# Criss-cross attention: the row energies of the next batch taken up at another point of each chunk, and one wait of GpSimd left out

## Chip, cores and metric

One Trainium2 chip, one of its cores. The metric is the device time in microseconds of one execution of the kernel; lower is better. Names of engines: TensorE (PE in the profile, PEld its weight loads), VectorE (DVE), ScalarE (ACT), GpSimd (POOL), SyncE (SP, which issues every DMA).

## What is computed

The input x has 8 batches of 512 channels by 96 rows by 96 columns, in float32. Each position attends to its own row and its own column:

```python
q = einsum('oc,bchw->bohw', Wq, x) + bq     # 64 channels
k = einsum('oc,bchw->bohw', Wk, x) + bk     # 64 channels
v = einsum('oc,bchw->bohw', Wv, x) + bv     # 512 channels
energy_H = einsum('bchw,bcgw->bhwg', q, k) - 1e30 * eye(H)
energy_W = einsum('bchw,bchv->bhwv', q, k)
att = softmax(concatenate([energy_H, energy_W], -1), -1)
out_H = einsum('bcgw,bhwg->bchw', v, att[..., :H])
out_W = einsum('bchv,bhwv->bchw', v, att[..., H:])
return gamma * (out_H + out_W) + x
```

## The kernel before

The 96 image rows of a batch are cut into 24 chunks of 4 rows (CHUNKS, ROWS). For each batch b the kernel has a column stage (attention along columns, `attend_column`) and a row stage. In the row stage chunk n has its attention rows added into Y (`attend_row(n+2, r)` on TensorE, `add_row` on VectorE), is split into a rounded high part (`round_y` on ScalarE) and a rest (`low_y` on VectorE, line 772), and is projected with Wv in four parts (`project(n, c)`, line 1134), whose results VectorE adds to x (`finish(n, c)`, line 881), after which the chunk is stored.

Each engine runs its own program, in an order written out by hand, and they meet in semaphores. Within the row stage of batch b, the energies of batch b+1 are computed in between: in the chunks n = A_FIRST..A_LAST = 6..17, two chunks each, a_now[0] and a_now[1], of its row energies; in n = 18..22 its column energies (b_now). The first batch has a prologue and the last one no successor, so this happens seven times.

For one chunk m of the next batch the steps are: `load_xa` (SyncE), `round_x` (ScalarE, line 579), `low_x` (VectorE, line 767), `project_kq` (TensorE, line 1032), `keep_kq` and `round_kq` (ScalarE, lines 595, 602, 603), `low_kq` (GpSimd, lines 496 and 499), `copy_k` (ScalarE, line 608), `split_row_energies` (TensorE, line 1054), `add_energies` (VectorE: twice line 805, once line 808), `row_exponentials` (ScalarE, line 623) and `store_row_energies` (SyncE). Column energies take `gather_q`, `gather_k`, `column_energies` (line 1068), `shift` and so on.

Three PSUM banks serve the attention rows, so `attend_row` for row i waits until `add_row` has emptied the bank of row i-3. `finish(n, c)` frees the projection's bank, two of which alternate. What is waited for in each step stands in the functions below.

Of the kernel before, what the change touches and what calls it, by code (L numbers as in the profile page):

```python
# [61 lines left out]
def criss_cross_attention(nc, x, x_col, x_row, wqk_t, wv_t, bqk, bv, gamma, out):  # L62
# [12 lines left out]
    with ctx:  # L75
# [145 lines left out]
        def past(s, n):  # L221
            return n + START[s]
# [9 lines left out]
        def split_no(a, m):  # L232
            return (a - 1) * CHUNKS + m + 1
# [41 lines left out]
        def _(sp):  # L275
# [84 lines left out]
            def row_stage(b, more):  # L360
                load_xres(b, 0)
                load_p(b, CHUNKS + 4)
                for n in range(CHUNKS):
                    a_now = a_chunks(n) if more else []
                    b_now = b_groups(n) if more else []
                    if n + 1 < CHUNKS:
                        load_xres(b, n + 1)
                    elif more:
                        load_p(b + 1, PRING)
                    if more and n + 2 == A_FIRST:  # L370
                        load_xa(b + 1, 0)
                        load_xa(b + 1, 1)
                    if more and A_FIRST < n <= A_LAST + 1:
                        store_row_energies(b + 1, 2 * (n - A_FIRST) - 2)
                    if a_now and a_now[0] == 0:
                        load_xa(b + 1, 2)
                    if 2 * n + 6 < PIECES:
                        load_xt(b, 1, 2 * n + 6)
                    if n + 5 < CHUNKS:
                        load_p(b, CHUNKS + n + 5)  # L380
                    if more and n == CHUNKS - 2:
                        first_loads(b + 1)
                    if a_now:
                        if a_now[1] + 2 < CHUNKS:
                            load_xa(b + 1, a_now[1] + 2)
                        if a_now[0]:
                            store_row_energies(b + 1, a_now[0] - 1)
                        if a_now[1] + 3 < CHUNKS:
                            load_xa(b + 1, a_now[1] + 3)
                    if b_now and b_now[0] == 0:  # L390
                        store_row_energies(b + 1, CHUNKS - 1)
                    for g in b_now[:3]:
                        store_column_energies(b + 1, g)
                    if n + 1 < CHUNKS:
                        store_out(b, n)
                    else:
                        for c in range(CT - 1 if more else CT):
                            store_last(b, c)
                    if 2 * n + 7 < PIECES:
                        load_xt(b, 1, 2 * n + 7)  # L400
                    for g in b_now[3:]:
                        store_column_energies(b + 1, g)
# [40 lines left out]
        def _(pool):  # L443
# [58 lines left out]
            def row_stage(b, more):  # L502
                scale(b, CHUNKS + 3)
                for n in range(CHUNKS):
# [13 lines left out]
                    if n + 4 < CHUNKS:  # L518
                        scale(b, CHUNKS + n + 4)
                    if a_now:  # L520
                        if n < A_LAST:
                            pool.wait_ge(y_lo_made, past(y_lo_made, (b * CHUNKS + n + 2) * HALVES))
                        low_kq(b + 1, a_now[1], CHUNKS + n + 4)
                    for g in b_now[3:]:
                        if g + 2 < CHUNKS:
# [35 lines left out]
        def _(act):  # L561
# [112 lines left out]
            def row_stage(b, more):  # L674
                round_y(b, 0)
                for n in range(CHUNKS):
# [27 lines left out]
                    elif n + 1 < CHUNKS:  # L704
                        round_y(b, n + 1)
                    if a_now:
                        copy_k(b + 1, a_now[1])
                        if n == A_LAST:
                            gather_q(b + 1, 0)
                        row_exponentials(b + 1, a_now[0])  # L710
                        if n == A_LAST:
                            gather_q(b + 1, 1)
                            row_exponentials(b + 1, a_now[1])
                    for g in b_now[3:]:
                        if g + 2 < CHUNKS:
                            gather_q(b + 1, g + 2)
# [42 lines left out]
        def _(dve):  # L759
# [137 lines left out]
            def row_stage(b, more):  # L897
# [12 lines left out]
                for n in range(CHUNKS):  # L910
# [32 lines left out]
                    if a_now and a_now[1] + 1 < CHUNKS:  # L943
                        low_x(b + 1, a_now[1] + 1)
                    finish(b, n, 2)
                    if b_now:
                        shift(b + 1, CHUNKS + b_now[2])
                        sum_z(b + 1, CHUNKS + b_now[1])
                    if turn_now:
                        turn(b + 1, 0)  # L950
                    if n + 2 < CHUNKS:
# [2 lines left out]
                        add_row(b, n + 2, 0)  # L954
                        low_y(b, n + 1, 1)
                        add_row(b, n + 2, 1)
                        if a_now:
                            add_energies(b + 1, a_now[0])
                    else:
                        if n + 1 < CHUNKS:  # L960
                            low_y(b, n + 1, 0)
# [5 lines left out]
                    if n + 2 < CHUNKS:  # L967
                        add_row(b, n + 2, 2)
                        add_row(b, n + 2, 3)
                    if more and n == A_LAST:  # L970
                        add_energies(b + 1, a_now[1])
                    for g in b_now[4:]:
                        shift(b + 1, CHUNKS + g)
                        sum_z(b + 1, CHUNKS + g - 1)
# [41 lines left out]
        def _(pe):  # L1016
# [41 lines left out]
            def column_energies(a, g):  # L1058
                pe.wait_ge(q_gathered, past(q_gathered, a * CHUNKS + g + 1))
                pe.wait_ge(k_gathered, past(k_gathered, a * CHUNKS + g + 1))  # L1060
                if a and g < 2:
                    pe.wait_ge(e_added, past(e_added, split_no(a, CHUNKS - 1) * 2))
                else:
                    pe.wait_ge(e_shifted, past(e_shifted, shift_no(a, CHUNKS + g - 2)))
                if a and g == 1:
# [80 lines left out]
            def row_stage(b, more):  # L1146
# [5 lines left out]
                for n in range(CHUNKS):  # L1152
# [29 lines left out]
                        attend_row(b, n + 2, 1)  # L1182
                    if b_now:
                        column_energies(b + 1, b_now[3])
                    if n + 2 < CHUNKS:
                        attend_row(b, n + 2, 2)
                        attend_row(b, n + 2, 3)
                    if more and n == A_LAST:
                        split_row_energies(b + 1, a_now[1])
                    for g in b_now[4:]:  # L1190
                        column_energies(b + 1, g)

# [54 lines left out]
```

## Time and profile before

| | |
|---|---|
| median of 3 runs | 3688.54 us (3688.02 to 3688.89) |
| profiled execution | 3688.54 us |
| its span, first to last instruction | 3686.8 us |
| TensorE busy | 3634.3 us, 99% |
| VectorE busy | 2677.8 us, 73% |
| ScalarE busy | 1867.5 us, 51% |
| GpSimd busy | 965.6 us, 26% |
| mean granted TensorE clock | 0.994 |
| one batch (594.1 to 1047.5 us) | 453.4 us |
| one chunk of the row stage, n = 7 to 16 (455.71 to 472.52 us is n = 15) | 16.81 us |

Times in the timelines are microseconds from the start of the span. A busy time is the union of an engine's instructions; matmuls are pipelined, so that each lasts longer than the distance between two of them. "idle before" is how long the engine had nothing to run, and the name behind the arrow is what ended that. "L772" is line 772 of the kernel.

### The profile page before, as it was taken

To read this page: it belongs to the slowest core of one execution; us is meant where nothing else is said; L and a number is where in the kernel's file an instruction comes from. 1 tells how busy PE (TensorE), PEld (TensorE's weight loads), DVE (VectorE), ACT (ScalarE), POOL (GpSimd) and SP (SyncE) were. 2 spreads that over 40 slices of the span, in tenths; PEclk is the share of its full clock that TensorE was granted. 3 is DMA by queue.
4 is the path that set the end of the run, shared out by engine and by line. 5 is a ranking of instruction groups with operands and counts; after the bars stand their busy time and mean duration, and the time that the engine had idled before them with its cause. 6 is when DMAs were issued, how large, how long until landed. Compare 5 with 4: busy or idle time off the path is not lost.

```text
span 3686.8 us, 67894 instructions
## 1 busy us (share of the span) xinstructions
PE 3634.3 (99%) x26296; PEld 3611.4 (98%) x26296; DVE 2677.8 (73%) x4326; ACT 1867.5 (51%) x3647; POOL 965.6 (26%) x1128
## 2 busy tenths in 40 slices
PE   8799999999999999999999999999999999999999
PEld 7799999999999999999999999999999999999999
DVE  7767787677876778767787677866778667786555
ACT  8525764257642676426754267542775427654111
POOL 1412243122431224202242022421224212342000
PEclk9899999999999999999999999999999999999999
DMA  8688868888698876977859787697776978769665
GB/s 273 171 237 259 267 199 244 230 269 261 196 250 238 262 259 195 257 238 260 261 176 269 236 264 256 181 266 242 257 250 199 263 242 258 237 207 256 210 208 181
DMA packets 333966, 874.01 MB, mean 237 GB/s; under 512 B 34640, under 2 KB 186704, under 8 KB 333648
## 3 DMA queue, kind: packets, MB, share of 16 engines
q1 hardware_dynamic: 333648, 869.67, 77.7%
q8 instruction: 211, 3.46, 0.4%
q14 instruction: 107, 0.88, 0.1%
HBM read 661.92 MB, written 207.62 MB: 236 GB/s over the span
## 4 chain that ended last, share of the span: by engine, by line
PE 96%; DVE 2%; issue 0%; DMA 0%; ACT 0%; POOL 0%; SPq 0%; DVEq 0%; ACTq 0%; POOLq 0%
PE bank L1134 44%; PE bank L1101 19%; PE bank L1122 18%; PE bank L1032 10%; PE bank L1068 3%; PE bank L1054 2%; DVE Sy L772 1%; DVE E L793 0%; PE bank L1086 0%; PE bank L1029 0%; PE bank L1042 0%; DMA e_scratch<-E 0%; DVE Y L872 0%; DVE mx_c L788 0%; ACT Sy L650 0%
## 5 line engine op out<-in xcount | busy, mean ns | idle before, releaser
L1134 PE MATMUL bank<-Sy,Wv_hi 128*128 128x384 f32 x6144 | 1588.6, 339 | 3.6 <-DVE Sy L772 3.6
L1134 PEld LDWEIGHTS bank<-Sy,Wv_hi 128*128 128x128 f32 x6144 | 1090.1, 189 | 7.2 <-issue 4.8
L1134 PE MATMUL bank<-Sy,Wv_lo 128*128 128x384 f32 x3072 | 1030.6, 335 | 0.0
L881 DVE SCALAR_TENSOR_TENSOR Y<-bank,bv_sb,Y 128x384 f32<-128x384 f32 x768 | 466.3, 612 | 405.4 <-PE bank L1134 404.4
L1122 PE MATMUL bank<-Pt,XT 128*128 128x96 f32 x6144 | 717.3, 274 | 0.3
L1122 PEld LDWEIGHTS bank<-Pt,XT 128*128 128x128 f32 x6144 | 713.7, 192 | 1.6 <-DVE Y L872 1.5
L1101 PE MATMUL bank<-Pt,XT 128*128 128x96 f32 x6144 | 690.4, 276 | 1.0 <-issue 1.0
L1101 PEld LDWEIGHTS bank<-Pt,XT 128*128 128x128 f32 x6144 | 689.6, 193 | 1.2 <-issue 1.2
L650 ACT ACTIVATE Sy<-Y 128x768 fp32r<-128x768 f32 x384 | 311.9, 838 | 687.1 <-PE bank L1134 649.2
L1134 PEld LDWEIGHTS bank<-Sy,Wv_lo 128*128 128x128 f32 x3072 | 579.0, 188 | 0.0
L477 POOL TENSOR_TENSOR Pe<-Pe,F 128x384 f32<-128x384 f32 x336 | 279.8, 835 | 1076.9 <-DMA Pe<-e_scratch 1041.5
L767 DVE TENSOR_TENSOR Sx<-XA,Sx 128x768 fp32r<-128x768 f32 x348 | 334.3, 964 | 291.1 <-ACT Sx L579 291.1
L637 ACT ACTIVATE Y<-bank 128x384 f32<-128x384 f32 x384 | 327.0, 852 | 416.6 <-PE bank L1101 416.6
L865 DVE COPY Y<-bank 128x384 f32<-128x384 f32 x384 | 317.6, 828 | 200.0 <-PE bank L1101 180.3
L496 POOL TENSOR_TENSOR q_split<-KQ,k_split 64x384 fp32r<-64x384 f32 x168 | 169.3, 1008 | 1051.8 <-DVE Sy L772 553.0
L872 DVE TENSOR_TENSOR Y<-bank,Y 128x384 f32<-128x384 f32 x768 | 400.2, 547 | 9.1 <-PE bank L1122 8.9
L772 DVE TENSOR_TENSOR Sy<-Y,Sy 128x768 fp32r<-128x768 f32 x384 | 380.9, 992 | 5.1 <-ACT Sy L650 5.1
L1032 PE MATMUL bank<-Sx,Wqk_hi 128*128 128x384 f32 x1416 | 368.5, 341 | 10.0 <-DVE Sx L767 10.0
L623 ACT ACTIVATE E<-E,mx_r 96x96 f32<-96x96 f32 x672 | 243.7, 364 | 172.1 <-DVE mx_r L808 171.9
L579 ACT ACTIVATE Sx<-XA 128x768 fp32r<-128x768 f32 x348 | 288.1, 832 | 41.9 <-PE bank L1032 31.5
L1032 PEld LDWEIGHTS bank<-Sx,Wqk_hi 128*128 128x128 f32 x1416 | 250.8, 189 | 10.3 <-issue 10.3
L859 DVE STREAM_TRANSPOSE Pt<-Pe 128x384 f32<-128x384 f32 x336 | 234.9, 699 | 29.4 <-PE bank L1101 4.2
(83 smaller groups left out, 3122.6 us busy)
## 6 DMA issues: line engine op xcount, KB each, us to landing
XT<-in_x_col SPq DMA_DIRECT2D x384, 384.0 KB, 5.7
XT<-in_x_row SPq DMA_DIRECT2D x384, 384.0 KB, 5.9
Y<-in_x SPq DMA_DIRECT2D x192, 768.0 KB, 6.6
out<-Y SPq DMA_DIRECT2D x184, 768.0 KB, 4.4
XA<-in_x SPq DMA_DIRECT2D x180, 768.0 KB, 5.0
e_scratch<-E SPq DMA_DIRECT2D x384, 144.0 KB, 3.0
Pe<-e_scratch SPq DMA_DIRECT2D x336, 144.0 KB, 5.4
XA_first<-in_x SPq DMA_DIRECT2D x12, 768.0 KB, 6.3
```

Source lines behind the costliest of these rows:

```text
L579: nc.scalar.activation(sx(a, m)[:, 0, cts, :], xa(a, m)[:, cts, :], ACT.Copy).then_inc(x_hi_made, 1)
L637: nc.scalar.activation(to, oc_ps[i % CBANKS][:, 0:CT * N].rearrange("p (t n r) -> p t n r", t=CT, r=ROWS), ACT.Copy).then_inc(c_moved_act, 1)
L650: nc.scalar.activation(Sy[:, 0, cts, :], Y[:, n + 1, cts, :], ACT.Copy).then_inc(y_hi_made, 1)
L767: nc.vector.tensor_tensor(sx(a, m)[:, 1, cts, :], xa(a, m)[:, cts, :], sx(a, m)[:, 0, cts, :].bitcast(F32), ALU.subtract).then_inc(x_lo_ma ...
L772: nc.vector.tensor_tensor(Sy[:, 1, halves[h], :], Y[:, n + 1, halves[h], :], Sy[:, 0, halves[h], :].bitcast(F32), ALU.subtract).then_inc(y ...
L865: nc.vector.tensor_copy(to, oc_ps[i % CBANKS][:, 0:CT * N].rearrange("p (t n r) -> p t n r", t=CT, r=ROWS))\
L872: nc.vector.tensor_tensor(at, or_ps[i % RBANKS][:, 0:CT * N].rearrange("p (t n) -> p t n", t=CT), at, ALU.add).then_inc(r_added, 1)
L881: nc.vector.scalar_tensor_tensor(at, proj_ps[c % 2][:, 0:CP], bv_sb[:, c:c + 1], at, op0=ALU.add, op1=ALU.add).then_inc(out_made, 1)
L1032: last = nc.tensor.matmul(ps[:, 0:CP], w[:, ct, :], sx(a, m)[:, lo, ct, :], start=(ct == 0 and n == 0), stop=(ct == CT - 1 and n == 2))
L1101: last = nc.tensor.matmul(oc_ps[i % CBANKS][:, ct * N:(ct + 1) * N], XT[:, j % XRING, u, ct * P:(ct + 1) * P], Pt[:, g % 2, r * N:(r + 1) ...
L1122: last = nc.tensor.matmul(or_ps[i % RBANKS][:, ct * N:(ct + 1) * N], XT[:, j % XRING, u, ct * P:(ct + 1) * P], Pt[:, n % 2, r * N:(r + 1) ...
L1134: last = nc.tensor.matmul(proj_ps[c % 2][:, 0:CP], w[:, ct, at], Sy[:, lo, ct, :], start=(ct == 0 and k == 0), stop=(ct == CT - 1 and k == 2))
```

## The change

Each engine's order in the row stage is edited; no instruction of computation is added or taken away.

- SyncE: the load of x for chunk a_now[0]+2 moves from the end of a chunk (as a_now[1]+3 of the chunk before) to ahead of the XT load; the load for a_now[1]+2 goes behind the store of row energies a_now[0]-1.
- GpSimd: the wait on `y_lo_made` ahead of `low_kq(a_now[1])` is left out.
- ScalarE: `row_exponentials(a_now[0])` goes ahead of `copy_k(a_now[1])`; the order of the two gathers of q at n = 17 changes.
- VectorE: `add_energies(a_now[0])` goes from behind `add_row(n+2, 1)` to ahead of `finish(n, 3)`; at n = 17 `add_energies(a_now[1])` goes ahead of `add_row(n+2, 2)`.
- TensorE: at n = 17 the last `split_row_energies` goes ahead of attention rows 2 and 3; the first two `column_energies` wait for the exponentials of the last row chunk instead of for its addition.

```diff
@@ -372,8 +372,8 @@
                         load_xa(b + 1, 1)
                     if more and A_FIRST < n <= A_LAST + 1:
                         store_row_energies(b + 1, 2 * (n - A_FIRST) - 2)
-                    if a_now and a_now[0] == 0:
-                        load_xa(b + 1, 2)
+                    if a_now and a_now[0] + 2 < CHUNKS:
+                        load_xa(b + 1, a_now[0] + 2)
                     if 2 * n + 6 < PIECES:
                         load_xt(b, 1, 2 * n + 6)
                     if n + 5 < CHUNKS:
@@ -381,12 +381,10 @@
                     if more and n == CHUNKS - 2:
                         first_loads(b + 1)
                     if a_now:
+                        if a_now[0]:
+                            store_row_energies(b + 1, a_now[0] - 1)
                         if a_now[1] + 2 < CHUNKS:
                             load_xa(b + 1, a_now[1] + 2)
-                        if a_now[0]:
-                            store_row_energies(b + 1, a_now[0] - 1)
-                        if a_now[1] + 3 < CHUNKS:
-                            load_xa(b + 1, a_now[1] + 3)
                     if b_now and b_now[0] == 0:
                         store_row_energies(b + 1, CHUNKS - 1)
                     for g in b_now[:3]:
@@ -518,8 +516,6 @@
                     if n + 4 < CHUNKS:
                         scale(b, CHUNKS + n + 4)
                     if a_now:
-                        if n < A_LAST:
-                            pool.wait_ge(y_lo_made, past(y_lo_made, (b * CHUNKS + n + 2) * HALVES))
                         low_kq(b + 1, a_now[1], CHUNKS + n + 4)
                     for g in b_now[3:]:
                         if g + 2 < CHUNKS:
@@ -704,13 +700,12 @@
                     elif n + 1 < CHUNKS:
                         round_y(b, n + 1)
                     if a_now:
+                        row_exponentials(b + 1, a_now[0])
                         copy_k(b + 1, a_now[1])
-                        if n == A_LAST:
-                            gather_q(b + 1, 0)
-                        row_exponentials(b + 1, a_now[0])
-                        if n == A_LAST:
-                            gather_q(b + 1, 1)
-                            row_exponentials(b + 1, a_now[1])
+                    if more and n == A_LAST:
+                        gather_q(b + 1, 0)
+                        gather_q(b + 1, 1)
+                        row_exponentials(b + 1, a_now[1])
                     for g in b_now[3:]:
                         if g + 2 < CHUNKS:
                             gather_q(b + 1, g + 2)
@@ -943,6 +938,8 @@
                     if a_now and a_now[1] + 1 < CHUNKS:
                         low_x(b + 1, a_now[1] + 1)
                     finish(b, n, 2)
+                    if a_now:
+                        add_energies(b + 1, a_now[0])
                     if b_now:
                         shift(b + 1, CHUNKS + b_now[2])
                         sum_z(b + 1, CHUNKS + b_now[1])
@@ -954,8 +951,8 @@
                         add_row(b, n + 2, 0)
                         low_y(b, n + 1, 1)
                         add_row(b, n + 2, 1)
-                        if a_now:
-                            add_energies(b + 1, a_now[0])
+                        if more and n == A_LAST:
+                            add_energies(b + 1, a_now[1])
                     else:
                         if n + 1 < CHUNKS:
                             low_y(b, n + 1, 0)
@@ -967,8 +964,6 @@
                     if n + 2 < CHUNKS:
                         add_row(b, n + 2, 2)
                         add_row(b, n + 2, 3)
-                    if more and n == A_LAST:
-                        add_energies(b + 1, a_now[1])
                     for g in b_now[4:]:
                         shift(b + 1, CHUNKS + g)
                         sum_z(b + 1, CHUNKS + g - 1)
@@ -1059,7 +1054,7 @@
                 pe.wait_ge(q_gathered, past(q_gathered, a * CHUNKS + g + 1))
                 pe.wait_ge(k_gathered, past(k_gathered, a * CHUNKS + g + 1))
                 if a and g < 2:
-                    pe.wait_ge(e_added, past(e_added, split_no(a, CHUNKS - 1) * 2))
+                    pe.wait_ge(e_exped, past(e_exped, e_no(a, CHUNKS - 1)))
                 else:
                     pe.wait_ge(e_shifted, past(e_shifted, shift_no(a, CHUNKS + g - 2)))
                 if a and g == 1:
@@ -1182,11 +1177,11 @@
                         attend_row(b, n + 2, 1)
                     if b_now:
                         column_energies(b + 1, b_now[3])
+                    if more and n == A_LAST:
+                        split_row_energies(b + 1, a_now[1])
                     if n + 2 < CHUNKS:
                         attend_row(b, n + 2, 2)
                         attend_row(b, n + 2, 3)
-                    if more and n == A_LAST:
-                        split_row_energies(b + 1, a_now[1])
                     for g in b_now[4:]:
                         column_energies(b + 1, g)
 
```

## Rows read from the trace of the kernel before

**Rows 1.** The profile page: span, and busy time of each engine.

```profile
span 3686.8 us, 67894 instructions
PE 3634.3 (99%) x26296; PEld 3611.4 (98%) x26296; DVE 2677.8 (73%) x4326; ACT 1867.5 (51%) x3647; POOL 965.6 (26%) x1128
```

**Rows 2.** TensorE's waits, whole span: us in total, times, longest.

```profile
PE bank L1054 <- DVE E L805: 11.6, 7, 1.7
```

**Rows 3.** TensorE in n = 16: a piece of the chain, then a timeline row.

```profile
474.88 2.08 PE bank L1134 x12
...
485.70 3.71 PEld L1122 LDWEIGHTS bank<-Pt,XT 128*128 128x128 f32 x32
```

**Rows 4.** VectorE's timeline around n = 16: start us, us, instruction.

```profile
472.46 1.01 DVE L805 TENSOR_REDUCE E<-bank 96x192 f32<-96x384 f32 x2
...
473.97 1.01 DVE L872 TENSOR_TENSOR Y<-bank,Y 128x384 f32<-128x384 f32 x2
...
477.27 0.61 DVE L881 SCALAR_TENSOR_TENSOR Y<-bank,bv_sb,Y 128x384 f32<-128x384 f32 x1
...
479.71 0.55 DVE L808 TENSOR_REDUCE mx_r<-E 96x4 f32<-96x384 f32 x1
...
483.29 0.96 DVE L767 TENSOR_TENSOR Sx<-XA,Sx 128x768 fp32r<-128x768 f32 x1 [1.90 <-ACT Sx L579]
...
485.51 1.18 DVE L881 SCALAR_TENSOR_TENSOR Y<-bank,bv_sb,Y 128x384 f32<-128x384 f32 x2
486.61 0.95 DVE L772 TENSOR_TENSOR Sy<-Y,Sy 128x768 fp32r<-128x768 f32 x1
487.47 0.55 DVE L872 TENSOR_TENSOR Y<-bank,Y 128x384 f32<-128x384 f32 x1
```

**Rows 5.** ScalarE's timeline in n = 16.

```profile
480.30 0.37 ACT L623 ACTIVATE E<-E,mx_r 96x96 f32<-96x96 f32 x1 [1.53 <-DVE mx_r L808]
...
481.87 0.52 ACT L608 ACTIVATE k_split<-KQ 64x384 fp32r<-64x384 f32 x1
...
485.09 0.58 ACT L603 ACTIVATE q_split<-bank,bqk_sb 64x384 fp32r<-64x384 f32 x1
```

**Rows 6.** GpSimd's timeline behind n = 15.

```profile
472.15 1.00 POOL L496 TENSOR_TENSOR q_split<-KQ,k_split 64x384 fp32r<-64x384 f32 x1 [7.13 <-DVE Sy L772]
```

**Rows 7.** VectorE's timeline in n = 6: `finish(6, 3)`.

```profile
317.94 0.62 DVE L881 SCALAR_TENSOR_TENSOR Y<-bank,bv_sb,Y 128x384 f32<-128x384 f32 x1 [1.71 <-PE bank L1134]
```

**Rows 8.** XA, 320 to 505 us: time from issue to landing.

```profile
DMA to landing us min/median/max: 4.2/4.7/6.1
```

**Rows 9.** All engines' timeline in n = 17.

```profile
502.52 2.82 PEld L1122 LDWEIGHTS bank<-Pt,XT 128*128 128x128 f32 x24
...
503.21 0.99 POOL L499 TENSOR_TENSOR k_split<-KQ,k_split 64x384 fp32r<-64x384 f32 x1
503.42 1.60 DVE L772 TENSOR_TENSOR Sy<-Y,Sy 128x768 fp32r<-128x768 f32 x1
...
503.75 0.52 ACT L608 ACTIVATE k_split<-KQ 64x384 fp32r<-64x384 f32 x1
...
505.54 0.97 PEld L1122 LDWEIGHTS bank<-Pt,XT 128*128 128x128 f32 x8 [0.20 <-DVE Y L872]
...
508.41 0.57 PE L1054 MATMUL bank<-k_split,q_split 128*96 128x192 f32 x4 [1.74 <-DVE E L805]
```

**Rows 10.** Chain; a timeline row; two stretches (PE, PEld, DVE, ACT, POOL busy, PEclk, DMA).

```profile
504.94 0.54 DVE Y L872
...
508.98 3.67 PE bank L1134 x12
...
1414.67 0.57 PE L1054 MATMUL bank<-k_split,q_split 128*96 128x192 f32 x4 [1.22 <-DVE E L805]
...
497.70:517.70 20.00, 18.22 (x118) 17.88 (x117) 13.25 (x22) 12.91 (x35) 8.13 (x11) 0.91 0.48 156
...
1415.30:1419.00 3.70, 3.70 (x27) 3.65 (x26) 3.56 (x8) 3.65 (x17) 2.15 (x3) 1.00 0.84 266
```

## The prediction, made before the changed kernel was run

> **What bounds the kernel now.** I read the busy times first [rows 1]: TensorE is busy 3634.3 of 3686.8 us, so only what makes TensorE wait, or slows its clock, can move the time. Its list of waits comes next; the largest entry of the overlapped row stage is 11.6 us before the split energies (line 1054, seven waits, one in each batch but the last) [rows 2]. The reader is to see how little there is to win, and that the chunks in between are full: a chunk with energies of the next batch repeats every 16.81 us (the table above) with no wait of TensorE at all. So I then read one such chunk (n = 16, around 472.5 to 489.4 us) engine by engine [rows 3 to 6], since the edits all sit on the other engines' orders, and looked for how close each of them is to becoming the bound. After that come the two end chunks of the stretch, n = 6 [rows 7] and n = 17 [rows 9].
>
> What the chunk shows: TensorE's attention weights start to load at 485.70 and the 32 loads go at 3.54/32 = 0.11 us each, so the fourth row (r = 3) starts loading at 485.70 + 24 x 0.1106 = 488.36. That row reuses the bank that `add_row(n+2, 0)` empties, and VectorE does that at 487.47, 0.55 long, so until 488.02 [rows 3, 4]. In n = 17, where the same bank is late, the addition ends at 504.94 + 0.54 = 505.48 and the load starts at 505.54, 0.06 us behind [rows 9, 10]. Slack of TensorE at this point: 488.36 - 488.02 - 0.06 = 0.28 us. That is the number on which the forecast turns.
>
> **The change, part by part.**
>
> *1. `add_energies(a_now[0])` moves on VectorE from behind `add_row(n+2, 1)` to ahead of `finish(n, 3)`.* It is two L805 reductions and one L808; in the trace it holds VectorE from 472.46 to the next start at 473.97, 1.51 us [rows 4]. Its input (split energies of the same chunk) is there when `finish(n, 2)` has run, so it doesn't wait; it just puts 1.51 us ahead of `finish(n, 3)`, `low_y(n+1, 0)` and `add_row(n+2, 0)`. Before, it ran behind both additions that TensorE is waiting for, and no wait of TensorE hung on it in these chunks; now it lies on the way to the bank with 0.28 us of slack.
>
> Does VectorE get there earlier to make up for it? Its order from `finish(n, 0)` on is a chain without free play: L881 at 477.27, L767, the energies of the chunk before with L808 at 479.71, then ScalarE's exponentials start at 480.30 having waited 1.53 us for that L808, then in an unbroken row `copy_k` at 481.87 and from 482.39 the halves of `round_x`, for the first of which VectorE has waited 1.90 us, then the two L767 (483.29 the first) and `finish(n, 2)` at 485.51 [rows 4, 5]. So everything hangs on when `finish(n, 0)` runs. TensorE ends that projection at 474.88 + 2.08 = 476.96 [rows 3]; with a start lag of some hundredths the earliest start is about 476.99, 0.28 us ahead of what was measured. That 0.28 is gained, because part 3 lets ScalarE round earlier so that VectorE is free by then. It can't gain more: TensorE itself then holds the chain.
>
> Stall of TensorE in each such chunk: 1.51 - 0.28 (earlier start) - 0.28 (slack) = 0.95 us, and, as each chunk's chain starts again from TensorE's own projection, the next chunk stalls as much again. I take 0.97 us with rounding. It holds for n = 7 to 16, the ten chunks that have a full chain, in seven batches: 70 x 0.97 = 67.9 us. Bounds for one chunk: 0.65 us (the chain starts 0.3 us earlier still) and 1.25 us (no earlier start at all).
>
> In n = 6 there is no chunk before, `finish(n, 3)` waits 1.71 us for TensorE at 317.94 [rows 7] and the reductions fit into that idle time. In n = 17 no `low_x` is left and `finish(n, 3)` waits likewise; nothing is lost to this part in either.
>
> *2. The wait of GpSimd on `y_lo_made` goes.* GpSimd's subtractions for chunk a_now[1] start in the trace only after `low_y`, 7.1 us idle (seen in the chunk before, n = 15) [rows 6]; without the wait they start when ScalarE has written q_split (L603 at 485.09, 0.58 long, so 485.67 [rows 5], and 0.28 earlier by part 1). Two of 1.0 us with gaps of 0.1 us end at 485.4 + 0.15 + 2.1 = 487.6. Such an overlap has a price that the trace shows in n = 17, which has no such wait already: L772 took 1.60 us instead of 0.95 while GpSimd's L499 ran from 503.21 [rows 9], +0.65 us. But by part 1 `low_y(n+1, 0)` now begins at 486.61 - 0.28 + 1.51 = 487.84, 0.2 us after GpSimd is done, and reductions out of PSUM keep their length beside GpSimd (two L805 from 472.46 in 1.01 us, L496 from 472.15) [rows 4, 6]. So I price it at nothing for n = 7 to 16, with 0.65 us each as the other bound. In n = 6 `finish(n, 3)` isn't late, `low_y` starts 0.54 us behind it, at 318.48 [rows 7], and the subtractions run until about 319.2: `add_row` ends 0.65 us later, against a slack of 0.28, so 0.37 us x 7 = 2.6 us.
>
> The Trainium skill, page SBUF — State Buffer, section Who interferes with whom, says that a VectorE instruction with two inputs in SBUF contends with a GpSimd instruction that reads SBUF, and that the second one blocks until the first is done, while a reduction never contends. The 1.60 us row agrees; by the full rule the blocked L772 would end at 504.20 + 0.95 = 505.15, and it ended at 505.02. It speaks against removing the wait, and is the third rival below.
>
> *3. ScalarE: `row_exponentials(a_now[0])` ahead of `copy_k(a_now[1])`; VectorE's L808 now ends at about 487.8 instead of 491.* Both then end before TensorE's first half of the next `project_kq` lets `round_x` go on. No cost; it yields the 0.28 us of part 1.
>
> *4. SyncE's queue.* `load_xa(a+1)` moves from the end of a chunk to the next one, behind the store of row energies and ahead of the XT load. In n = 16 it goes out about 1 us behind the last `low_y`, which ends ahead of the L805 at 472.46 [rows 4], so at some 473.1 to 473.5; such a load landed in 4.2 to 6.1 us [rows 8], so by 479.6, and is read at 482.39 [rows 5]: 2.8 us to spare. Behind it wait only an XT and a weights load that are used a chunk later. `store_out` is no longer behind it but 1.2 us later through part 1; hidden too. If the cover went, each us of lateness would be a us of TensorE in each of 70 chunks.
>
> *5. n = 17 and 18.* The last split energies move ahead of attention rows 2 and 3, and ScalarE does the exponentials of chunk 22 ahead of `copy_k(23)`. Before, copy_k started at 503.75 [rows 9]; now four exponentials come first (481.87 - 480.30 = 1.57 us [rows 5]), so it ends at 503.75 + 1.57 + 0.52 = 505.84 and TensorE, which has loaded two rows by 502.52 + 1.77 = 504.29, waits 1.6 us for it. Then come 0.33 us of energies and 1.77 us for the two rows: the projection loads at 508.0 instead of 508.7. The waits of 0.20 and 1.74 us [rows 9] thus become one of 1.6: 0.7 us gained. The column energies now wait for the exponentials of chunk 23: VectorE's two L805 end at about 508.3, which in the trace released TensorE at 508.41 [rows 9] and stands in the same place now, L808 takes 0.55 more and the exponentials 1.5 us, which gives 510.4, when TensorE is ready at 510.1: 0.3 us lost. Net 0.4 x 7 = 2.8 us gained.
>
> *6. The clock.* After the wait of 1.74 us the 12 matmuls of a projection took 3.67 instead of 2.08 us, about the lower of the two levels (1.2 instead of 2.4 GHz), and the granted clock of the 20 us around it is 0.91; after the wait of 1.22 us at 1414.67 it stayed at 1.00 [rows 3, 10]. The 20 us stretch reads 0.91 in five of the seven batches. That is 5 x 1.6 = 8 us now. The new wait of 1.6 us lies between the two lengths; I count half as saved: 4 us, bounds 0 and 8. The new 0.97 us stalls are shorter than the 1.22 us one that did no harm, so I count no fall for them.
>
> **Sum.** 67.9 + 2.6 - 2.8 - 4 = +63.7 us. The profiled execution took 3688.54 us (1.7 us around its span), which is also the median of the three, so 3752 us.
>
> **Rivals.**
> - *Faster: VectorE catches up.* If VectorE and ScalarE come to the reductions a whole microsecond earlier than I have it, `add_row` still makes the bank and only part 5 counts: the wait before line 1054 and its clock fall, -2.8 to -11.6 and up to -8, so 3669 to 3683 us. It decides where the stall per chunk is under about 0.1 us. For it speaks that VectorE idles, 1.90 us in one piece in each chunk [rows 4]; against it that this idle time lies inside the chain that ScalarE sets.
> - *Same.* A stall of 0.05 to 0.2 us in each chunk that the gains of part 5 and 6 balance.
> - *Collision on top.* GpSimd's subtractions still run when `low_y` begins: 0.65 us more in 70 chunks, 45.5 us, 3798 us. My margin is 0.2 us; it decides if GpSimd is later, or VectorE earlier, by that. The Trainium skill, page SBUF — State Buffer, section Who interferes with whom, would have such an overlap block VectorE in the same way.
> - *The clock falls at each stall.* 1.6 us more in each of 70 chunks, 112 us, 3864 us. Against it the 1.22 us wait with the clock at 1.00, a single case; for it that attention keeps the array less busy around it.
>
> **How the numbers follow.** Forecast (stall of 0.65 to 1.25 us, 3725 to 3775): 0.69. Collision: 0.10. Clock: 0.07. Faster: 0.09. Same: 0.05. The slower share is 0.86. The range runs from 3715, under the low bound of the stall, to 3802, over the collision; what is left out is the clock rival, the faster and the same ones and a bit beyond. 0.2%, 7.4 us here, is about what a measurement of this kernel can tell from no change.
>
> **What would show it.** TensorE's waits list gets a row "L1122 <- DVE Y L872" with about 70 waits of near 1 us in all some 68 us, chunks of n = 7 to 16 repeat every 17.8 us, L772 stays at 0.95 us in them and reads 1.60 in n = 6, the wait before L1054 is released by ScalarE's L608 at about 1.6 us, and the granted clock stays near 0.99. The prediction is wrong if L881 of `finish(n, 0)` starts well before TensorE ends its projection plus 0.03 us (it can't by the semaphores), if the exponentials no longer wait for L808, if L772 is at 1.60 throughout, or if the clock row of the stretch goes under 0.95.

## The result, and the profile after

The changed kernel took 3753.77 us (median of 4 runs, 3752.32 to 3754.83) against 3688.72 us: a ratio of 1.0176, 95% interval 1.0158 to 1.0194. The forecast was 3752 us. The total is as forecast, but three of the terms behind it are not, and they nearly cancelled: the stalls in the regular chunks were some 8 us smaller, late loads that the forecast had at nothing cost 13 us, and the tail gained 3 us more. The sections below take them apart.

The page of the changed kernel, span, busy times, and the chain that ended last by engine and by line. Where the lines moved: finish is L876, low_y L767, add_row L867, add_energies L800 and L803, the exponentials L619, copy_k L604, the split energies L1049, attention rows L1117, project_kq L1027, the value projection L1129.

```profile
span 3752.2 us, 67817 instructions
PE 3647.9 (97%) x26296; PEld 3611.6 (96%) x26296; DVE 2687.9 (72%) x4326; ACT 1882.3 (50%) x3647; POOL 966.6 (26%) x1128
PE 69%; DVE 14%; ACT 7%; DMA 5%; issue 4%; SPq 0%; POOL 0%; DVEq 0%; ACTq 0%; POOLq 0%
PE bank L1129 29%; PE bank L1096 18%; PE bank L1117 12%; PE bank L1027 5%; DMA XA<-in_x 5%; DVE E L800 3%; PE bank L1063 3%; DVE Sy L767 3%; ACT Sx L575 3%; DVE Y L876 2%; ACT E L619 2%; DVE mx_r L803 2%; DVE Sx L762 2%; DVE Y L867 1%; ACT KQ L591 1%
```

TensorE is no more the whole chain, and the chain has 5% of a DMA in it, the load of x. The waits of TensorE in the changed kernel (us in total, times, longest), then those of its weight loads:

```profile
PE bank L1117 <- DVE Y L867: 52.6, 71, 1.7
...
PE bank L1049 <- ACT k_split L604: 8.1, 7, 1.2
...
PE bank L1063 <- ACT E L619: 1.9, 6, 0.3
...
PEld bank L1117 <- DVE Y L867: 65.7, 78, 1.9
```

The first row is new: attention row 3 waits for `add_row`. The second stands where [rows 2] had 11.6 us. The third is the new wait of the column energies.

One regular chunk, first VectorE's timeline, then TensorE's weight loads, GpSimd's and ScalarE's:

```profile
413.83 0.62 DVE L876 SCALAR_TENSOR_TENSOR Y<-bank,bv_sb,Y 128x384 f32<-128x384 f32 x1 [1.23 <-PE bank L1129]
...
416.28 0.55 DVE L803 TENSOR_REDUCE mx_r<-E 96x4 f32<-96x384 f32 x1
...
419.86 0.96 DVE L762 TENSOR_TENSOR Sx<-XA,Sx 128x768 fp32r<-128x768 f32 x1 [1.90 <-ACT Sx L575]
...
422.07 0.61 DVE L876 SCALAR_TENSOR_TENSOR Y<-bank,bv_sb,Y 128x384 f32<-128x384 f32 x1
422.60 1.01 DVE L800 TENSOR_REDUCE E<-bank 96x192 f32<-96x384 f32 x2
423.64 0.55 DVE L803 TENSOR_REDUCE mx_r<-E 96x4 f32<-96x384 f32 x1
424.12 0.60 DVE L876 SCALAR_TENSOR_TENSOR Y<-bank,bv_sb,Y 128x384 f32<-128x384 f32 x1
424.64 0.94 DVE L767 TENSOR_TENSOR Sy<-Y,Sy 128x768 fp32r<-128x768 f32 x1
425.51 0.55 DVE L867 TENSOR_TENSOR Y<-bank,Y 128x384 f32<-128x384 f32 x1
```

```profile
408.47 0.97 PEld L1117 LDWEIGHTS bank<-Pt,XT 128*128 128x128 f32 x8 [1.34 <-DVE Y L867]
...
426.11 0.97 PEld L1117 LDWEIGHTS bank<-Pt,XT 128*128 128x128 f32 x8 [0.75 <-DVE Y L867]
426.99 0.19 PEld L1027 LDWEIGHTS bank<-Sx,Wqk_hi 128*128 128x128 f32 x1
```

```profile
423.49 0.99 POOL L497 TENSOR_TENSOR k_split<-KQ,k_split 64x384 fp32r<-64x384 f32 x1
```

```profile
416.86 0.38 ACT L619 ACTIVATE E<-E,mx_r 96x96 f32<-96x96 f32 x1 [1.50 <-DVE mx_r L803]
```

`finish(n, 0)` at 413.83 waits for TensorE, as forecast, and the whole chain of [rows 4, 5] follows with its 1.50 and 1.90 us waits, to the end of `add_row` at 426.06 and the load of row 3 at 426.11. From row 3 to row 3 it is 17.64 us, against 16.81 before. GpSimd is done at 424.48, 0.16 us ahead of `low_y`, which keeps its 0.94 us. The 1.34 us wait at 408.47 is of another kind. SyncE's issues ahead of it, then ScalarE's rounding that reads the load:

```profile
391.07 0.33 SPq L329 DMA_DIRECT2D Y<-in_x  x1
391.45 0.50 SPq L294 DMA_DIRECT2D e_scratch<-E  x1
391.99 0.56 SPq L284 DMA_DIRECT2D XA<-in_x  x1
```

```profile
401.34 0.84 ACT L575 ACTIVATE Sx<-XA 128x768 fp32r<-128x768 f32 x1 [0.62 <-DMA XA<-in_x]
```

The load took 9.3 us to land, with 768 KB of Y issued 0.9 us ahead of it, and ScalarE stood for 0.62 us. The longest landing of an XA load in 320 to 505 us went from 6.1 us [rows 8] to 9.3 us, the median from 4.7 to 6.1. Over all seven batches, from n = 6 to n = 17, the XA loads fall into two groups: the 70 issued 0.85 to 1.15 us behind a Y load landed in 6.9 to 9.9 us, the other 77, issued at least 7 us behind one, in 4.3 to 6.4.

To see where the 65.4 us of span went I cut each of the seven overlapped batches at the first weight load of `project_kq(a_now[0])` in each chunk:

| us, seven batches | before | after | difference |
|---|---|---|---|
| column stage up to n = 6 | 1152.9 | 1152.6 | -0.3 |
| from the project_kq of n = 6 to that of n = 17 | 1292.0 | 1367.6 | +75.6 |
| from there to the end of the batch | 728.3 | 718.6 | -9.7 |

The 10 x 7 regular chunks have a median of 17.67 us; 19 of them are more than 0.1 us longer. n = 6 went from 16.43 to 16.72 us in six of the seven; in the fifth batch it took 17.49 us (17.48 in experiment 3 too), which was not looked into.

### The profile page after: what moved, and what is told of

Same layout as the page of the kernel before. It is cut to its first block, busy times and chain, and to the rows that moved or that the text cites. A ratio compares the mean times of both kernels' runs of the same rounds, so it can differ in the third digit from the quotient of the medians.

```text
span 3752.2 us, 67817 instructions
## 1 busy us (share of the span) xinstructions
PE 3647.9 (97%) x26296; PEld 3611.6 (96%) x26296; DVE 2687.9 (72%) x4326; ACT 1882.3 (50%) x3647; POOL 966.6 (26%) x1128
## 4 chain that ended last, share of the span: by engine, by line
PE 69%; DVE 14%; ACT 7%; DMA 5%; issue 4%; SPq 0%; POOL 0%; DVEq 0%; ACTq 0%; POOLq 0%
PE bank L1129 29%; PE bank L1096 18%; PE bank L1117 12%; PE bank L1027 5%; DMA XA<-in_x 5%; DVE E L800 3%; PE bank L1063 3%; DVE Sy L767 3%; ACT Sx L575 3%; DVE Y L876 2%; ACT E L619 2%; DVE mx_r L803 2%; DVE Sx L762 2%; DVE Y L867 1%; ACT KQ L591 1%
## 5 line engine op out<-in xcount | busy, mean ns | idle before, releaser
L1129 PE MATMUL bank<-Sy,Wv_hi 128*128 128x384 f32 x6144 | 1584.1, 338 | 3.6 <-DVE Sy L767 3.6
L1129 PEld LDWEIGHTS bank<-Sy,Wv_hi 128*128 128x128 f32 x6144 | 1086.3, 188 | 7.2 <-issue 4.8
L1129 PE MATMUL bank<-Sy,Wv_lo 128*128 128x384 f32 x3072 | 1027.8, 335 | 0.0
L876 DVE SCALAR_TENSOR_TENSOR Y<-bank,bv_sb,Y 128x384 f32<-128x384 f32 x768 | 469.8, 612 | 481.2 <-PE bank L1129 480.3
L1117 PE MATMUL bank<-Pt,XT 128*128 128x96 f32 x6144 | 735.4, 275 | 53.0 <-DVE Y L867 52.6
L1117 PEld LDWEIGHTS bank<-Pt,XT 128*128 128x128 f32 x6144 | 719.6, 192 | 65.8 <-DVE Y L867 65.7
L1096 PE MATMUL bank<-Pt,XT 128*128 128x96 f32 x6144 | 689.6, 275 | 1.2 <-issue 1.0
L1129 PEld LDWEIGHTS bank<-Sy,Wv_lo 128*128 128x128 f32 x3072 | 576.6, 188 | 0.0
L867 DVE TENSOR_TENSOR Y<-bank,Y 128x384 f32<-128x384 f32 x768 | 393.8, 547 | 9.0 <-PE bank L1117 9.0
L767 DVE TENSOR_TENSOR Sy<-Y,Sy 128x768 fp32r<-128x768 f32 x384 | 385.4, 1004 | 5.1 <-ACT Sy L646 5.1
L1027 PE MATMUL bank<-Sx,Wqk_hi 128*128 128x384 f32 x1416 | 372.0, 344 | 9.4 <-DVE Sx L762 9.4
L619 ACT ACTIVATE E<-E,mx_r 96x96 f32<-96x96 f32 x672 | 243.7, 364 | 154.0 <-DVE mx_r L803 154.0
L1027 PEld LDWEIGHTS bank<-Sx,Wqk_hi 128*128 128x128 f32 x1416 | 253.0, 190 | 9.5 <-issue 9.5
```

Source lines behind the costliest of these rows:

```text
L619: last = nc.scalar.activation(row, row, ACT.Exp, bias=mx_r[:, at], accum_out=zs_r[:, at])
L767: nc.vector.tensor_tensor(Sy[:, 1, halves[h], :], Y[:, n + 1, halves[h], :], Sy[:, 0, halves[h], :].bitcast(F32), ALU.subtract).then_inc(y ...
L867: nc.vector.tensor_tensor(at, or_ps[i % RBANKS][:, 0:CT * N].rearrange("p (t n) -> p t n", t=CT), at, ALU.add).then_inc(r_added, 1)
L876: nc.vector.scalar_tensor_tensor(at, proj_ps[c % 2][:, 0:CP], bv_sb[:, c:c + 1], at, op0=ALU.add, op1=ALU.add).then_inc(out_made, 1)
L1027: last = nc.tensor.matmul(ps[:, 0:CP], w[:, ct, :], sx(a, m)[:, lo, ct, :], start=(ct == 0 and n == 0), stop=(ct == CT - 1 and n == 2))
L1096: last = nc.tensor.matmul(oc_ps[i % CBANKS][:, ct * N:(ct + 1) * N], XT[:, j % XRING, u, ct * P:(ct + 1) * P], Pt[:, g % 2, r * N:(r + 1) ...
```

## The experiments

Times are medians; each ratio is to the kernel before, run on the same chip beside it.

**1. The order of the loads, in the changed kernel.**

```diff
-                    if a_now and a_now[0] + 2 < CHUNKS:
-                        load_xa(b + 1, a_now[0] + 2)
+                    if a_now and a_now[0] == 0:
+                        load_xa(b + 1, 2)
...
+                        if a_now[1] + 2 < CHUNKS:
+                            load_xa(b + 1, a_now[1] + 2)
                         if a_now[0]:
                             store_row_energies(b + 1, a_now[0] - 1)
-                        if a_now[1] + 2 < CHUNKS:
-                            load_xa(b + 1, a_now[1] + 2)
+                        if a_now[1] + 3 < CHUNKS:
+                            load_xa(b + 1, a_now[1] + 3)
```

> The changed kernel with SyncE's order of the kernel before (the load of x for the chunk after next goes out at the end of a chunk again); all else as changed. Theory: in the changed kernel the load goes out behind the Y load and the energy store and now and then lands after ScalarE wants it; that makes 14.2 of the 75.7 us that the chunks of n = 6 to 17 lost, so this kernel takes about 3740 us, every such chunk repeats every 17.65 us and VectorE-released waits of attention row 3 are all about 0.75 us. Rival: the late loads come from traffic of another kind, or the time is made up elsewhere; then it stays at 3754 us.

Measured 3740.35 us, ratio 1.0137 (1.0122 to 1.0152). The regular chunk still has its median of 17.67 us, none is more than 0.1 us longer, and the stretch is 1354.8 us, 12.8 less than in the changed kernel. Landings of XA in 320 to 505 us are 4.1 to 5.8 us. So the new order of SyncE costs about 13 us in the changed kernel.

**2. The same order of loads alone, in the kernel before.**

The diff is the reverse of that of experiment 1, put into the kernel before.

> The kernel before with SyncE's new order alone. Theory: the load of x goes out right behind the Y load and the energy store and lands late now and then, as in the changed kernel, where it cost 13 to 14 us; here ScalarE's energies are stored later in the chunk (its exponentials run later), so the load goes out later still, and the cost is at least as large: 3702 to 3720 us. Rival: late loads hurt only where the chain through VectorE is already the bound; then 3689 us.

Measured 3689.47 us, ratio 1.0004 (0.9995 to 1.0014): no cost, and my expectation was wrong. In this kernel the exponentials, and so the energy store that SyncE waits for, come later, and the load goes out clear of the Y load. SyncE in it:

```profile
470.90 0.33 SPq L329 DMA_DIRECT2D Y<-in_x  x1
474.45 0.34 SPq L294 DMA_DIRECT2D e_scratch<-E  x1
474.83 0.46 SPq L284 DMA_DIRECT2D XA<-in_x  x1
```

3.9 us lie between the two loads instead of 0.9, and it landed in 4.7 to 6.3 us there. The load is late only where two edits meet: the new place in SyncE's queue and the earlier exponentials. That the shorter distance is what makes it slow fits the traces of four kernels: over the seven batches the median landing was 7.4 us at 0.9 us behind the Y load (changed kernel), 5.1 at 2.9 us (experiment 4), 5.7 at 3.9 us (here) and 4.3 at 6 us and more (experiment 1). Only the step to 0.9 us is large, and the distance was not varied by itself.

**3. VectorE's move alone, in the kernel before.**

```diff
                     finish(b, n, 2)
+                    if a_now:
+                        add_energies(b + 1, a_now[0])
...
                         add_row(b, n + 2, 1)
-                        if a_now:
-                            add_energies(b + 1, a_now[0])
```

> The kernel before with a single edit: VectorE's add_energies of a_now[0] ahead of finish(n, 3) in every chunk. Theory: 1.51 us more on the way to add_row against a slack of 0.28, and without ScalarE's new order the chain doesn't start earlier, so about 1.2 us of stall in each of 70 chunks: 3688.7 + 84 = about 3773 us. If ScalarE's order does not matter for it, the stall is 0.85 as in the changed kernel, and the time about 3748 us. Rival: the move costs little and the other edits made the loss: under 3700 us.

Measured 3749.6 us, ratio 1.0161 (1.0145 to 1.0176). Taken by the total this looks like the second reading, and it isn't: the regular chunk is 17.94 us, 1.13 longer than before, near the 1.2 expected, and the stretch is 78.4 us longer. Without the other edits attention row 3 is 1.12 us late in the median chunk, 0.29 more than in the changed kernel, which fits the 0.28 that part 1 of the prediction gave to the earlier start. I had forgotten n = 17 in the sum: there the reductions fit into idle time, the wait at line 1054 is gone, and the stretch from n = 17 to the end of the batch is 18.2 us shorter. So VectorE's move alone makes all of the loss, and more of it than in the changed kernel, because GpSimd's subtractions, `copy_k` and the exponentials then follow later. ScalarE's timeline in this kernel:

```profile
427.97 0.52 ACT L608 ACTIVATE k_split<-KQ 64x384 fp32r<-64x384 f32 x1 [4.21 <-POOL q_split L496]
```

**4. Half of VectorE's move, in the changed kernel.** The maximum is split off add_energies and, for n = 7 to 16, stands behind add_row(n+2, 1) again.

```diff
                     if a_now:
-                        add_energies(b + 1, a_now[0])
+                        add_energies(b + 1, a_now[0], peak=n in (A_FIRST, A_LAST))
...
                         add_row(b, n + 2, 1)
+                        if a_now and A_FIRST < n < A_LAST:
+                            peak_of(b + 1, a_now[0])
```

> The changed kernel, in which for n = 7 to 16 only the two sums over PSUM (line 805 before) are ahead of finish(n, 3) and the maximum (line 808 before) is back behind add_row(n+2, 1). Theory: the stall follows what stands ahead of the bank, so it shrinks by 0.47 us in each of 70 chunks: the chunk repeats every 17.2 us and the time is about 3721 us. Rival: the later maximum holds up ScalarE's exponentials and through them the next chain, and the time is near 3754 us.

Measured 3718.82 us, ratio 1.0081 (1.0068 to 1.0095). The total is as expected, the chunk is not quite: 17.34 us where I had 17.2, a stall of 0.52 us. What made up for it is that nearly all of the 12 to 13 us of late loads is gone too (five chunks are more than 0.1 us longer, by 1.5 us in all): the exponentials come later, and 8 of the XA loads instead of 70 go out within 2 us of a Y load. The stall follows what stands ahead of the bank, but 0.33 us of 0.47 per chunk, not all: the later maximum makes ScalarE and the next chain later, as the rival had it in part. VectorE's timeline has `finish(n, 0)` start at 429.87 behind a `low_x` that waited for ScalarE, and no longer behind a wait for TensorE:

```profile
429.00 0.96 DVE L762 TENSOR_TENSOR Sx<-XA,Sx 128x768 fp32r<-128x768 f32 x1 [2.10 <-ACT Sx L575]
429.87 0.61 DVE L881 SCALAR_TENSOR_TENSOR Y<-bank,bv_sb,Y 128x384 f32<-128x384 f32 x1
```

**5. GpSimd's wait left out, alone, in the kernel before.**

```diff
                     if a_now:
-                        if n < A_LAST:
-                            pool.wait_ge(y_lo_made, past(y_lo_made, (b * CHUNKS + n + 2) * HALVES))
                         low_kq(b + 1, a_now[1], CHUNKS + n + 4)
```

> The kernel before with a single edit: GpSimd's wait on y_lo_made left out. Theory: GpSimd's two subtractions now run beside the first low_y of each chunk, which takes up to 1.6 us instead of 0.95, against 0.28 us of slack: 0.37 us in each of about 77 chunks, 28 us, so about 3717 us; up to 1.0 us each and 3760 if the low_y is held for both subtractions. Rival: the wait protects nothing, and the time is 3689 us.

Measured 3719.02 us, ratio 1.0079 (1.0062 to 1.0096), with 17.26 us a chunk. The size is as expected, the place is not. VectorE's, GpSimd's and TensorE's timelines of a chunk:

```profile
472.46 1.09 DVE L770 TENSOR_TENSOR Sy<-Y,Sy 128x768 fp32r<-128x768 f32 x1
473.47 0.55 DVE L870 TENSOR_TENSOR Y<-bank,Y 128x384 f32<-128x384 f32 x1
473.94 1.28 DVE L770 TENSOR_TENSOR Sy<-Y,Sy 128x768 fp32r<-128x768 f32 x1
```

```profile
471.73 1.01 POOL L496 TENSOR_TENSOR q_split<-KQ,k_split 64x384 fp32r<-64x384 f32 x1 [4.01 <-ACT q_split L601]
472.81 1.59 POOL L499 TENSOR_TENSOR k_split<-KQ,k_split 64x384 fp32r<-64x384 f32 x1
```

```profile
471.30 3.74 PEld L1120 LDWEIGHTS bank<-Pt,XT 128*128 128x128 f32 x32
...
481.97 0.30 PEld L1030 LDWEIGHTS bank<-Sx,Wqk_hi 128*128 128x128 f32 x2 [0.43 <-ACT q_split L601]
```

Both `low_y` are longer (1.09 and 1.28 us instead of 0.95) and GpSimd's subtraction too (1.59 instead of 1.0). TensorE hardly waits at the bank. The delay runs on through the maximum, the exponentials and the roundings behind them on ScalarE, and TensorE waits at the second project_kq until ScalarE has written q_split (and so emptied the bank that project_kq writes). The Trainium skill, page SBUF — State Buffer, section Who interferes with whom, says that a VectorE instruction with two SBUF inputs and a GpSimd instruction that reads SBUF contend and that the one that issues second blocks. The trace agrees in direction: each of the three longer instructions started while the other engine's was running. It is a little milder than a full block, by which the second low_y would end 0.95 us behind GpSimd's end at 474.40, at 475.35; it ended at 475.22.

**6. GpSimd's wait put back, in the changed kernel.** The diff is the reverse of that of experiment 5.

> The changed kernel with GpSimd's wait on y_lo_made put back. Theory: in the changed kernel the subtractions are over before low_y begins, so the wait protects nothing there: 3754 us, within 3 us, with only n = 6 a little better (0.3 us in seven batches). Rival: the lack of the wait is part of the loss: then clearly under 3750 us.

Measured 3749.48 us, ratio 1.0160 (1.0145 to 1.0176), some 4 us under the changed kernel's. The stretch is 6.3 us shorter: n = 6 is back to 16.43 us (2 us in seven), late loads weigh 10.4 instead of 12.9 us, and the median chunk is 17.64 instead of 17.67 us. So in the changed kernel the missing wait costs 2 us in n = 6, as forecast, and next to nothing in the others.

**7. ScalarE's order alone, in the kernel before.**

```diff
+                        if n < A_LAST:
+                            row_exponentials(b + 1, a_now[0])
                         copy_k(b + 1, a_now[1])
                         if n == A_LAST:
                             gather_q(b + 1, 0)
-                        row_exponentials(b + 1, a_now[0])
-                        if n == A_LAST:
+                            row_exponentials(b + 1, a_now[0])
                             gather_q(b + 1, 1)
```

> The kernel before with ScalarE's new order alone in n = 6 to 16: exponentials of a_now[0] ahead of copy_k(a_now[1]). Theory: with VectorE's maximum still late, copy_k and with it the split energies of the odd chunk come late, round_kq follows them and TensorE waits at the second project_kq, as seen in the run with all edits but VectorE's (17.94 us a chunk): 0.7 to 1.1 us in each of 70 chunks, 3740 to 3766 us. Rival: that run's cost came from the meeting of GpSimd and VectorE, and the order alone costs nothing: 3689 us.

Measured 3737.58 us, ratio 1.0131 (1.0116 to 1.0146), 17.47 us a chunk. TensorE's waits in it:

```profile
PE bank L1033 <- ACT q_split L603: 25.8, 71, 0.4
```

The order is not free, as the prediction's part 3 had it for the changed kernel: it is free there only because VectorE's maximum is early too.

**8. All edits but VectorE's.** In the changed kernel add_energies(a_now[0]) goes back behind add_row(n+2, 1) for n = 6 to 16.

```diff
-                    if a_now:
+                    if a_now and n == A_LAST:
                         add_energies(b + 1, a_now[0])
...
+                        if a_now and n < A_LAST:
+                            add_energies(b + 1, a_now[0])
                         if more and n == A_LAST:
```

> The changed kernel with VectorE's add_energies(a_now[0]) back behind add_row(n+2, 1) for n = 6 to 16; n = 17 stays as changed. Theory: GpSimd's subtractions run beside low_y again as in the run without GpSimd's wait (0.45 us a chunk, 31 us), the tail's 9.7 us are gained, and late loads of x cost nothing to 14 us: 3710 to 3724 us. Rival: the remaining edits are harmless and leave the tail's gain alone: 3679 us.

Measured 3767.49 us, ratio 1.0213 (1.0199 to 1.0227): slower than the changed kernel, and neither of my two readings. The chunk is 17.94 us. TensorE's waits in it:

```profile
PE bank L1029 <- ACT q_split L599: 42.5, 77, 0.6
```

Not one wait for the bank worth naming is left (0.7 us in all); the same waits as in 5 and 7 take its place, larger than in either. The weight loads of the split energies wait for `copy_k` as well:

```profile
PEld bank L1051 <- ACT k_split L604: 29.9, 78, 1.3
```

VectorE's move thus costs when it stands alone, and saves 14 us once the other edits are in. Half of that is in the tail: from n = 17 to the end of the batches this kernel takes 726.2 us, 2.1 less than before, where the changed kernel gains 9.7 with the same edits of n = 17. So the tail's gain can be lost again through what the chunks ahead of it leave behind; how was not looked into.

**9. The edits of n = 17 and 18 alone, in the kernel before.**

```diff
+                    if more and n == A_LAST:
+                        split_row_energies(b + 1, a_now[1])
                     if n + 2 < CHUNKS:
                         attend_row(b, n + 2, 2)
                         attend_row(b, n + 2, 3)
-                    if more and n == A_LAST:
-                        split_row_energies(b + 1, a_now[1])
...
                     finish(b, n, 2)
+                    if a_now and n == A_LAST:
+                        add_energies(b + 1, a_now[0])
...
+                        if n == A_LAST:
+                            row_exponentials(b + 1, a_now[0])
+                            copy_k(b + 1, a_now[1])
...
-                    pe.wait_ge(e_added, past(e_added, split_no(a, CHUNKS - 1) * 2))
+                    pe.wait_ge(e_exped, past(e_exped, e_no(a, CHUNKS - 1)))
```

> The kernel before with the change's edits for n = 17 and 18 alone (on all engines: reductions of chunk 22 ahead of finish(17, 3), split energies of chunk 23 ahead of attention rows 2 and 3, exponentials ahead of copy_k, column energies waiting for the exponentials). Theory: this is all the change gains, 9.7 us from the last project_kq chunk to the end of the batches, more than the 6.8 of the prediction since the clock never falls: about 3679 us. Rival: the gain belongs to the state that the chunks before leave behind; then it stays at 3688 us.

Measured 3678.71 us, ratio 0.9972 (0.9961 to 0.9984). The tail is 718.6 us for the seven batches, as in the changed kernel, so in the kernel before this gain stands by itself.

**10. A better tail.** As experiment 9, but ScalarE's order and the wait of the column energies stay as before.

> As the kernel before, but at n = 17 alone: reductions of chunk 22 ahead of finish(17, 3), where VectorE idles, and split energies of chunk 23 ahead of attention rows 2 and 3; ScalarE keeps copy_k ahead of the exponentials and the column energies keep their old wait. Theory: TensorE waits for nothing at line 1054 (0.20 and 1.74 us before, 1.15 in the changed kernel) and the clock does not fall, so 7 x 1.5 to 1.9 us plus 8 us of clock: about 3667 us. Rival: low_y is late for the projection of n = 18 then and eats it: about 3675 us.

Measured 3666.42 us, ratio 0.9937 (0.9924 to 0.9951), the fastest here and faster than both kernels. The tail is 705.4 us, 22.9 less than before. TensorE's weight loads and the stretch around n = 17 (columns as in [rows 10]):

```profile
504.10 0.43 PEld L1056 LDWEIGHTS bank<-k_split,q_split 128*96 128x96 f32 x4
```

```profile
498.00:518.00 20.00, 20.00 (x148) 19.95 (x147) 16.32 (x28) 15.43 (x36) 11.02 (x14) 1.00 0.54 163
```

TensorE is busy for 20.00 of 20 us, where [rows 10] had 18.22 at a clock of 0.91. The rival, a late `low_y`, did not come.

## Why the prediction was right or wrong, point by point

**VectorE's move (forecast 67.9 us, measured 60).** The mechanism is shown: experiment 3 makes the loss alone and experiment 4 scales it. The chain starts at `finish(n, 0)`, held by TensorE, as forecast; 12.23 us from there to the end of add_row (forecast 12.26). The term that was mis-sized is the slack. The prediction spaced the weight loads by 3.54/32 = 0.11 us and so had row 3 start at 488.36. In the trace of the kernel before, the last eight of the 32 loads, which are row 3, start 0.08 us later:

```profile
488.44 0.97 PEld L1122 LDWEIGHTS bank<-Pt,XT 128*128 128x128 f32 x8
```

So the slack was 488.44 - 488.02 - 0.06 = 0.36 us and not 0.28, and the same sum gives 1.51 - 0.28 - 0.36 = 0.87 us. The measured stall is 0.83 us: row 3 starts 0.94 us behind the load ahead of it, where 0.11 is the distance without a wait. (The 0.75 us in the row count from the end of that load.) The chunk is longer by as much, 0.83 us in the one shown and 0.86 in the median. The step from 0.95 to 0.97 "with rounding" rests on no row.

**GpSimd's wait (forecast 0 in the regular chunks, 2.6 us in n = 6).** Right in both for the changed kernel, by experiment 6 (2 us in n = 6). The bound I gave for its collision named the right size but the wrong place, by experiment 5: the delay reaches TensorE through ScalarE and not through the bank.

**ScalarE's order (forecast: no cost).** Right for the changed kernel alone. By experiment 7 the same order costs 48 us where the maximum is late. The forecast didn't say that its zero hung on VectorE's move.

**SyncE's queue (forecast: hidden, 2.8 us to spare).** This step failed. It took the landing times of the kernel before, 4.2 to 6.1 us, for a load that now goes out 0.9 us behind the Y load, and landed in 6.9 to 9.9. Experiment 1 puts the price at 13 us.

**The tail and the clock (forecast -2.8 and -4, measured -9.7 together).** TensorE's wait for copy_k is 1.15 us (1.32 between weight loads) instead of 1.6, and the column energies wait 1.9 us in all instead of 2.1. The clock is the larger part: I counted half of its 8 us as saved, and here it never fell. Before, the tail took 104.55 us in each of the five batches in which the clock fell and 103.01 in the one where it held after a wait of the same length, so the clock is 5 x 1.54 = 7.7 of the 9.7 us; that leaves 2.0 for the waits, where the forecast had 2.8. The changed kernel around n = 17, the counterpart of the 0.91 in [rows 10]:

```profile
504.30:524.30 20.00, 18.85 (x134) 18.55 (x133) 14.80 (x27) 13.51 (x37) 10.54 (x13) 1.00 0.54 157
```

**The sum.** 60.2 for the regular chunks (70 x 0.86), 2.8 for n = 6 (six times 0.29 and once 1.06), 12.9 for late loads, -9.7 for the tail, and -0.8 elsewhere and by rounding is 65.4 us, against 63.7 forecast. The agreement of the totals is luck in part: a term of 13 us was missing, and 8 and 3 us in the others made up for most of it.

**The rivals.** The clock falling at each stall is out: the 50 or so regular stalls of 0.75 us never brought it down, and the mean went from 0.994 to 0.996. But behind two of the longest waits at the bank, 1.87 and 1.66 us between weight loads at 1775.05 and 1812.86 us, both behind late loads of x, it did fall, and the chunks from there took 19.23 and 19.22 us. A stretch behind each wait, with the granted clock third from the end:

```profile
1776.70:1780.20 3.50, 3.50 (x13) 3.50 (x13) 1.52 (x3) 1.17 (x2) 0.00 (x0) 0.56 0.99 324
1814.50:1818.00 3.50, 3.50 (x14) 3.50 (x13) 1.53 (x3) 1.14 (x2) 0.00 (x0) 0.60 0.97 318
```

So the 13 us of late loads hold two falls of the clock: 3.5 x 0.44 + 3.5 x 0.40 = 2.9 us. The collision on top did not come, by 0.16 us. Nor did VectorE catch up; the upper end of that rival should read 3686 by its own terms (3688.5 - 2.8), not 3683.

## What to carry to other kernels

Where one engine is full, cost a move on another engine by the slack of the one handover that the moved work now stands ahead of, and follow the chain back to the point where the full engine itself holds it; from there it repeats in every round. Read that slack from the start of the very row that waits, not from a mean distance: 0.08 us was 6 us here. Take edits on several engines as one: three of the edits here cost 29, 48 and 60 us when made alone, and partly paid for each other when changed together. Work costs nothing where its engine waits anyway, and that place can be in one round only, as n = 17 here: experiment 10 gained 0.6% there.

## What the runs showed of the hardware

In the changed kernel a load of 768 KB landed in 6.9 to 9.9 us when it was issued 0.85 to 1.15 us behind another of its size (70 loads), and in 4.3 to 6.4 us when at least 7 us lay between them (77 loads); a landing time read off one order doesn't hold for another. (In the kernel before, a few loads with 6.7 us between took up to 7.9 us as well.) VectorE's reductions out of PSUM kept their 1.01 us beside a GpSimd subtraction [rows 4, 6], while `low_y`, with both inputs in SBUF, went from 0.95 to 1.28 us beside one in experiment 5. TensorE's granted clock fell after waits of 1.73 us behind 32 attention matmuls in five of six cases of the kernel before, after two of the five longest waits at the bank in the changed kernel (1.87 and 1.66 us between weight loads; it held after others of 1.88, 1.66 and 1.57), and neither after the regular ones of 0.75 us nor after the seven of 1.15 us. What tells the waits near 1.7 us apart stays open; it was not tried.
